# A 36-column gather table in place of the identity in an attention kernel's output transposes

## The chip, the core and the metric

The program runs on one core of one Trainium2 chip. The metric is the device time of one execution in microseconds (us). The core has TensorE (PE in the rows, its weight loads as PEld), VectorE (DVE), ScalarE (ACT), GpSimd (POOL) and SyncE (SP, which here only issues transfers). They run side by side and wait for one another by semaphores.

## The reference, cut to what matters

Four sequences of 256 tokens with 128 features pass through a conditioned linear layer, causal attention with 16 heads of 8 features, a mixture of experts (two of eight experts and a shared one) and a quantised output layer. The change lies in the attention, between the softmax and the output projection:

```
scores = einsum('bhqd,bhkd->bhqk', Q, K) / sqrt(8); masked where k > q
attn   = softmax(scores, axis=-1)
out    = einsum('bhqk,bhkd->bhqd', attn, V)     # 16 heads x 8 features
out    = out.transpose(0, 2, 1, 3).reshape(B, S, D)
x      = x + out @ Wo
```

The kernel takes the division of the softmax to the end. The values of each head carry a ninth column of ones, so that the weighted sum gives, with the 8 unnormalised features, the sum of the exponentials. It divides by that sum after a transpose that puts tokens on partitions.

## The kernel before, in words

The code is written by hand for each engine; an engine executes its list strictly in the order of the program, and nothing plans the order at run time. The loop on TensorE runs over the sequences b = 0 to 3. For each there are two stages. In the first, the experts of sequence b-1 run (`unit` and `down`, lines 818 and 854), mixed with the first scores of sequence b whose row maxima VectorE needs (`fill`, lines 876 and 879). In the second, `phase2(b)` (line 254) gives the order: 16 heads in four groups of four. For each head `score` issues three bf16 matmuls (lines 908, 909, 911) into one of three banks; ScalarE takes the exponential of them (line 485); a score may be written when the exponential three heads before is done. For each group j, `weigh` (line 926, "pv") multiplies the probabilities with the values of four heads, which lie side by side in the output as 4 x 32 partitions: 8 features, one sum, 23 rows of zeros. VectorE copies that [128, 256] result from PSUM (`raw`, line 642, `oT_raw`). `group_transpose` (line 931, "otr") then turns its two halves of 128 tokens around with `pe.transpose` against the 128 x 128 identity in float32, into one bank, `OTOK`. VectorE reads the sums there, takes reciprocals (line 647) and multiplies (two instructions of line 649) into `o_tok`. After the fourth group `project` transposes `o_tok` (line 949), multiplies with Wo (line 957), and VectorE adds the input (lines 661 to 664); with that the experts of sequence b can begin.

On TensorE the transposes of group j stand behind the second score of group j+1, for j = 0 and 1; those of group 2 stand behind the first scores of the next sequence (`fill` 0 and 1), in front of pv 3, and those of group 3 behind `fill` 2. In the last sequence there are no such fills.

Each group of transposes waits for VectorE's copy (`oraw_ready`), and for the reading of the group before (`otok_ready`), since all write the same bank. SyncE's queue begins with eight loads of inputs and constants and the shared expert's weights, in the order of line 302.

Of the kernel before, what the change touches and what calls it, by code (L numbers as in the profile page):

```python
# [30 lines left out]
B, S, D = 4, 256, 128  # L31
H, DK = 16, 8
G = 8
I = 512
QT = S // 128
# [2 lines left out]
UNITS = (TOPK + 1) * C  # L38
W3 = 2 * I + C * D
HC = 32  # L40
ROUND = 1.5 * 2.0 ** 23
QMAX, EPS = 127.0, 1e-8
MASKED = -1e30
# [21 lines left out]
MAXIMA = ((4,), (5, 6), (7,), (8, 9), (10,), (11,))  # L65


def build(nc, cond, xT, cw, cmask, cbias, attn_w, experts, shared, fw, fbias, rope, identity, masks,
          out):
    with ExitStack() as ctx:  # L70
        def sb(name, shape, dt=F32):
            return ctx.enter_context(nc.sbuf_tensor(name, shape, dt))

        def sem(name):
            return ctx.enter_context(nc.semaphore(name))
# [14 lines left out]
        rope_sb = sb("rope_sb", [128, 2, S])  # L90
        ident = sb("ident", [128, 128])
        ident_bf = sb("ident_bf", [128, 128], BF16)
        mask_sb = sb("mask_sb", [128, 2, 1, 128], BF16)
        ones = sb("ones", [128, 128])
        zeros = sb("zeros", [128, 1])
# [23 lines left out]
        kst = sb("kst", [ROWS_M, SLOTS, H, S], BF16)  # L119
        val = sb("val", [128, SLOTS, QT, H, HC])  # L120
        nmax = sb("nmax", [128, QT, H])
# [4 lines left out]
        oT_raw = sb("oT_raw", [128, 2, S])  # L126
# [25 lines left out]
        OTOK, OTT, WO = bank[5], bank[5], bank[7]  # L152
# [4 lines left out]


        ld = {n: sem("ld_" + n) for n in ("y", "x", "cw", "cmask", "cbias", "aw", "shared", "fw", "fb",
                                          "rope", "ident", "mask", "x_rest")}  # L160
        expert_in = [sem(f"expert_in{k}") for k in range(TOPK)]
        stacked = [sem(f"stacked{i}") for i in range(SLOTS)]
        pads_ready = [sem(f"pads_ready{i}") for i in range(SLOTS)]
# [61 lines left out]
        def at_least(eng, s, n):  # L225

            if n > 0:
                eng.wait_ge(s, n)
# [53 lines left out]
        def stack_rows(eng, b, qk, part, done):  # L282

            dst, rows = ((qst, Q_PARTS), (kst, K_PARTS))[qk]
            for r in range(len(rows)):
                if rows[r] == part:
                    eng.dma_start(dst[r:ROWS:STEP, b % SLOTS, :, :], parts[:, b % 2, part, qk, :])\
                        .then_inc(done, 16)
# [11 lines left out]
        @block.sync  # L300
        def _(sp):
            for name, dst, src in (("cw", cw_sb[:], cw), ("x", xT_sb[:, 0:S], xT[:, 0:S]), ("rope", rope_sb[:], rope),
                                   ("mask", mask_sb[:], masks), ("ident", ident[:], identity),
                                   ("fw", fw_sb[:], fw), ("fb", fb_sb[:], fbias),
                                   ("x_rest", xT_sb[:, S:B * S], xT[:, S:B * S])):
                sp.dma_start(dst, src).then_inc(ld[name], 16)
            sp.dma_start(shared_sb[:], shared).then_inc(ld["shared"], 16)
            sp.wait_ge(topi_ready, 1)

            def stack(b):  # L310
                at_least(sp, score_done, H * (b - AHEAD))
                sp.wait_ge(pads_ready[b % SLOTS], 2)
                sp.wait_ge(kones_ready, b % SLOTS + 1)
                for part in range(3):
                    sp.wait_ge(parts_ready, 3 * b + part + 1)
                    stack_rows(nc.sync, b, 0, part, stacked[b % SLOTS])
                    if b > 0:
                        stack_rows(nc.sync, b, 1, part, stacked[b % SLOTS])

            def load_expert(b, k):  # L320

                at_least(sp, mix_done, UNITS * (b - 1) + C * (k + 1) if b else 0)
                e = sp.value_load(top_i[0:1, b, k:k + 1], min_val=0, max_val=G - 1)
                sp.dma_start(expert_sb[k][:], experts[bass.ds(e, 1), :, :].rearrange("e p n -> (e p) n"))\
                    .then_inc(expert_in[k], 16)

            def store(b):
                sp.wait_ge(res_ready, b + 1)
                sp.dma_start(out[b], res[:]).then_inc(stored, 16)

            stack(0)
            sp.wait_ge(k0_stacked, 16 * K0_DMAS)
            load_expert(0, 0)
            load_expert(0, 1)
            stack(1)
            stack(2)
            load_expert(1, 0)
            load_expert(1, 1)
            store(0)
            stack(3)  # L340
            for b in range(2, B):
                load_expert(b, 0)
                load_expert(b, 1)
                store(b - 1)
            store(B - 1)
            sp.wait_ge(stored, 16 * B)
# [198 lines left out]
        def _(dve):  # L545
            n = [0]

            def link(ins):

                n[0] += 1  # L550
                ins.then_inc(dve_step, 1)
                dve.wait_ge(dve_step, n[0])
# [18 lines left out]
            def quantized_weight():  # L571
# [7 lines left out]
                link(nc.vector.tensor_scalar(wq[:, 0], fw_sb[:], wstat[:, 2:3], QMAX, ALU.mult, ALU.min))  # L579
                link(nc.vector.tensor_scalar(wq[:, 1], wq[:, 0], -QMAX - 1.0, ROUND, ALU.max, ALU.add))  # L580
                nc.vector.tensor_scalar(wq_bf[:], wq[:, 1], -ROUND, None, ALU.add).then_inc(wqbf_ready, 1)

# [60 lines left out]

            def normalize(b, j):
                dve.wait_ge(otr_done, 4 * b + j + 1)
                src = OTOK[:, 0:S].rearrange("p (t h c) -> p t h c", t=QT, h=4)
                link(nc.vector.reciprocal(den[:, j % 2].unsqueeze(3), src[:, :, :, DK:DK + 1]))
                for t in range(QT):
                    ins = nc.vector.tensor_tensor(o_tok[:, t, 4 * j:4 * j + 4, :], src[:, t, :, 0:DK],
                                                  den[:, j % 2, t].unsqueeze(2).to_broadcast([128, 4, DK]), ALU.mult)  # L650
                ins.then_inc(otok_ready, 1)
# [14 lines left out]
            def quantize(b):  # L666
# [10 lines left out]
                for t in range(QT):  # L677
                    link(nc.vector.tensor_scalar(q_tok[:, 0, t], y[:, t], qstat[:, 2, t:t + 1], QMAX,
                                                 ALU.mult, ALU.min))
                link(nc.vector.tensor_scalar(q_tok[:, 1], q_tok[:, 0], -QMAX - 1.0, ROUND, ALU.max, ALU.add))  # L680
                nc.vector.tensor_scalar(q_bf[:], q_tok[:, 1], -ROUND, None, ALU.add).then_inc(q_ready, 1)
                dve.wait_ge(x1tok_done, b + 1)
# [44 lines left out]
            for b in range(B + 1):  # L727
# [26 lines left out]
                for what, i in phase2(b):  # L754
                    if what == "pv":
                        raw(b, i)
                        if i == H // 4 - 1 and b < B - 1:
                            row_max(b + 1, 0)
                    elif what == "otr":
                        normalize(b, i)  # L760
                    elif what == "qtr":
                        q_transposed(b - 1)
                    elif what == "ffn":
                        finish(b - 1)
# [3 lines left out]
        def _(pe):  # L768
# [161 lines left out]

            def group_transpose(b, j):
                pe.wait_ge(oraw_ready, 4 * b + j + 1)
                if j == 0:
                    pe.wait_ge(val_ready, min(b + AHEAD + 1, B))
                else:
                    pe.wait_ge(otok_ready, 4 * b + j)
                for t in range(QT):
                    ins = pe.transpose(OTOK[:, 128 * t:128 * t + 128],  # L938
                                       oT_raw[:, j % 2, 128 * t:128 * t + 128], ident[:])
                ins.then_inc(otr_done, 1)  # L940

            def project(b):
# [56 lines left out]
            for b in range(B + 1):  # L999
# [33 lines left out]
                for what, i in phase2(b):  # L1033
                    if what == "score":
                        score(b, i)
                    elif what == "pv":
                        weigh(b, i)
                    elif what == "otr":
                        group_transpose(b, i)
                    elif what == "qtr":  # L1040
                        q_transpose(b - 1)
                    elif what == "ffn":
                        output_layer(b - 1)
                    elif what == "early":
                        fill(b + 1, i)
                    elif what == "maxima":
                        maxima(b, i)
# [56 lines left out]
```

## Time and profile before

| | us |
|---|---|
| median of three runs | 184.75 (184.71 to 188.26) |
| profiled execution | 185.99 |
| its span, first to last instruction | 184.1 |
| TensorE busy with matmuls | 157.5 (86%) |
| VectorE busy | 121.9 (66%) |
| ScalarE busy | 79.2 (43%) |

The rows further down come from the profiled execution; times in them count from the start of its span. About 1.9 us of its time lie outside the span, and it is 1.24 us above the median of the runs. A matmul's recorded time runs from its start to its modelled end, and successive matmuls overlap, so the distance between starts tells what one costs.

### The profile page before, as it was taken

Reading aid. Unit: us, or ns where it says so; the run is one execution under the profiler, and the core shown is the slowest. Engines: PE = TensorE matmul, PEld = TensorE weight load, DVE = VectorE, ACT = ScalarE, POOL = GpSimd, SP = SyncE. Lnnn points to the kernel's source line nnn. Section 1 sums busy time; section 2 is a strip of 40 time slices with the busy share of each in tenths; the row PEclk is TensorE's granted clock in tenths of the full one; section 3 lists DMA queues with packets and bytes.
Section 4 is the critical chain, followed back from the end, with each engine's and each line's share of the span. In section 5 each row is a group of like instructions: output and inputs, shape, how many; then the busy total and the mean of one; then the engine's idle time right before and its main releaser. Section 6 shows DMA issues by size and latency. Waiting matters only on the chain.

```text
span 184.1 us, 3660 instructions
## 1 busy us (share of the span) xinstructions
PE 157.5 (86%) x1345; PEld 127.1 (69%) x1345; DVE 121.9 (66%) x304; ACT 79.2 (43%) x158; POOL 60.8 (33%) x52
## 2 busy tenths in 40 slices
PE   7647997856999999967999998999999699789951
PEld 7626984743665998934659987665899566579940
DVE  6959969694358983694599842748985266444363
ACT  4961021216570234862712337873223767623300
POOL 8991299992039400591050005005000500500000
PEclk9995899697899999996999999999999999999995
DMA  5910428610000335300132144010004500100000
GB/s 173 333 81 0 117 59 266 205 44 6 0 2 15 89 88 180 152 0 0 43 92 73 22 167 162 0 34 0 4 3 168 176 5 0 32 0 0 0 4 28
DMA packets 10866, 13.00 MB, mean 71 GB/s; under 512 B 1056, under 2 KB 9184, under 8 KB 10848
## 3 DMA queue, kind: packets, MB, share of 16 engines
q1 hardware_dynamic: 9248, 11.93, 20.1%
q10 hardware_dynamic: 1599, 0.84, 1.7%
q8 instruction: 11, 0.18, 0.4%
q14 instruction: 8, 0.06, 0.1%
HBM read 9.00 MB, written 0.52 MB: 52 GB/s over the span
## 4 chain that ended last, share of the span: by engine, by line
PE 64%; DVE 17%; POOL 7%; DMA 6%; issue 3%; ACT 1%; ACTq 0%; DVEq 0%; POOLq 0%
PE bank L818 16%; PE bank L854 10%; PE bank L926 7%; DMA qst<-nmT 6%; PE bank L807 5%; DVE nmax L621 5%; PE bank L908 5%; PE bank L909 3%; PE bank L879 3%; PE bank L876 3%; POOL kst L390 3%; PE bank L938 2%; PE bank L911 2%; PE bank L787 2%; POOL val L394 1%
## 5 line engine op out<-in xcount | busy, mean ns | idle before, releaser
L407 POOL TENSOR_TENSOR w_lo<-expert,w_hi 128x1024 fp32r<-128x1024 f32 x8 | 18.8, 2353 | 89.6 <-ACT w_hi L495 89.5
L472 ACT ACTIVATE gact<-bank 128x256 f32<-128x256 f32 x48 | 18.4, 384 | 49.2 <-PE bank L818 47.6
L485 ACT ACTIVATE probs<-bank 128x384 f32<-128x384 f32 x64 | 28.0, 494 | 15.7 <-PE bank L911 14.6
L621 DVE TENSOR_REDUCE nmax<-bank 128x2 f32<-128x512 f32 (+1 forms) x48 | 31.5, 682 | 2.9 <-PE bank L879 2.9
L818 PE MATMUL bank<-x_hi,w_hi 128*128 128x256 f32 x96 | 31.2, 327 | 1.8 <-ACT gact L472 1.1
L818 PE MATMUL bank<-x_lo,w_hi 128*128 128x256 f32 x96 | 26.8, 285 | 0.2
L818 PE MATMUL bank<-x_hi,w_lo 128*128 128x256 f32 x96 | 26.7, 280 | 0.0
L908 PE MATMUL bank<-mask_sb,ident_bf 128*128 128x256 bf16 x64 | 18.5, 290 | 3.9 <-DMA qst<-nmT 2.5
L612 DVE SCALAR_TENSOR_TENSOR act_<-bank,gate_w,gact 128x256 f32<-128x256 f32 x32 | 15.4, 482 | 8.6 <-ACT gact L472 8.4
L818 PEld LDWEIGHTS bank<-x_hi,w_hi 128*128 128x128 f32 x96 | 18.1, 189 | 4.1 <-ACT gact L472 1.7
L854 PE MATMUL bank<-expert,act_ 128*128 128x128 f32 x128 | 19.5, 274 | 0.0
L807 PE MATMUL bank<-ones 128*128 128x128 f32 x116 | 18.3, 323 | 1.0 <-POOL ones L387 1.0
L807 PEld LDWEIGHTS bank<-ones 128*128 128x128 f32 x116 | 17.9, 238 | 1.3 <-POOL ones L387 1.0
L879 PE MATMUL bank<-kst,qst 72*128 72x256 bf16 (+1 forms) x128 | 18.7, 250 | 0.0
L909 PE MATMUL bank<-qst,kst 75*128 75x256 bf16 x64 | 18.4, 288 | 0.0
L818 PEld LDWEIGHTS bank<-x_lo,w_hi 128*128 128x128 f32 x96 | 17.7, 188 | 1.0 <-DVE x_lo L664 1.0
L818 PEld LDWEIGHTS bank<-x_hi,w_lo 128*128 128x128 f32 x96 | 18.2, 190 | 0.0
L854 PEld LDWEIGHTS bank<-expert,act_ 128*128 128x128 f32 x128 | 17.1, 191 | 0.0
L876 PE MATMUL bank<-mask_sb,ident_bf 128*128 128x256 bf16 (+1 forms) x48 | 15.2, 317 | 1.0 <-DVE nmax L621 0.5
L926 PE MATMUL bank<-probs,val 128*32 128x256 f32 (+1 forms) x256 | 15.0, 356 | 0.1
L615 DVE TENSOR_TENSOR act_<-bank,gact 128x256 f32<-128x256 f32 x16 | 6.8, 425 | 12.2 <-ACT gact L472 10.7
L911 PE MATMUL bank<-qst,kst 75*128 75x128 bf16 x64 | 14.5, 226 | 0.0
(123 smaller groups left out, 258.3 us busy)
## 6 DMA issues: line engine op xcount, KB each, us to landing
expert<-in_experts SPq DMA_DIRECT2D x8, 768.0 KB, 4.5
qst<-parts SPq DMA_DIRECT2D x24, 64.0 KB
kst<-parts SPq DMA_DIRECT2D x18, 64.0 KB
shared_sb<-in_shared SPq DMA_DIRECT2D x1, 768.0 KB, 6.4
cw_sb<-in_cw SPq DMA_DIRECT2D x1, 512.0 KB, 3.5
out<-res SPq DMA_DIRECT2D x4, 128.0 KB, 1.9
xT_sb<-in_xT SPq DMA_DIRECT2D x1, 384.0 KB, 5.0
kst<-parts ACTq DMA_DIRECT2D x6, 64.0 KB
```

The source lines that it names most:

```text
L407: nc.gpsimd.tensor_tensor(w_lo[:, k], w[:, 0:2 * I], w_hi[:, k].bitcast(F32), ALU.subtract)\
L472: nc.scalar.activation(gact[:, u % 2], GATE[:, 0:S], ACT.Gelu_apprx_tanh).then_inc(gelu_ready, 1)
L485: nc.scalar.activation(probs[:, h % PSLOTS], ST_BANK[h % 3][:, 0:384], ACT.Exp, scale=ISQ).then_inc(exp_ready, 1)
L621: nc.vector.tensor_reduce(nmax[:, t, first:first + heads], S_BANK[f % 4][:].rearrange("p (h k) -> p h k", h=heads), AX.X, ALU.max, negate= ...
L807: pe.matmul(IDLE[:, 0:128], ones[:], ones[:], start=True, stop=True)
L818: return pe.matmul(dst[:, 0:S], w[:, k, col:col + 128], x[:], start=start, stop=stop)
L854: ins = pe.matmul(MIX[:, 128 * t:128 * t + 128], act_[:, u % 2, 128 * t:128 * t + 128], w[:, 2 * I + 128 * c:2 * I + 128 * c + 128], start ...
L876: pe.matmul(dst[:, :, 128 * t:128 * t + 128], ident_bf[:], mask_sb[:, 0].to_broadcast([128, heads, 128]), start=True, stop=False, skip_gro ...
L879: ins = pe.matmul(dst[:, i, :], qst[0:ROWS, b % SLOTS, first + i, 128 * t:128 * t + 128], kst[0:ROWS, b % SLOTS, first + i, 0:128 * (t + 1 ...
L908: pe.matmul(diag, ident_bf[:], mask_sb[:, 1].to_broadcast([128, 2, 128]), start=True, stop=False, skip_group_check=True)
L909: pe.matmul(dst[:, 0:S], kst[0:ROWS_M, b % SLOTS, h, 0:128], qst[0:ROWS_M, b % SLOTS, h, :], start=False, stop=False, skip_group_check=True)
L926: ins = pe.matmul(OT_BANK[j % 2][32 * i:32 * i + 32, lo:S], val[:, b % SLOTS, t, h, :], probs[:, h % PSLOTS, S * t:S * t + S - lo], start= ...
```

## The change

The identity as moving operand of the transposes is replaced with a table of 36 of its columns, those of the rows that hold features and sums (9 of each 32). The table is a new input that SyncE loads. The operation is no longer `pe.transpose` but an ordinary float32 matmul with `start` and `stop`; its output for each half is 36 columns wide instead of 128, and VectorE reads it with a stride of 9 columns per head instead of 32. Data type, counts and order of all other instructions stay.

```diff
+GATHERED = 4 * (DK + 1)
...
+        gather_sb = sb("gather_sb", [128, 4, DK + 1])
...
                                    ("fw", fw_sb[:], fw), ("fb", fb_sb[:], fbias),
+                                   ("gather", gather_sb[:], gather),
                                    ("x_rest", xT_sb[:, S:B * S], xT[:, S:B * S])):
...
             def normalize(b, j):
                 dve.wait_ge(otr_done, 4 * b + j + 1)
-                src = OTOK[:, 0:S].rearrange("p (t h c) -> p t h c", t=QT, h=4)
+                src = OTOK[:, 0:QT * GATHERED].rearrange("p (t h c) -> p t h c", t=QT, h=4)
...
             def group_transpose(b, j):
                 pe.wait_ge(oraw_ready, 4 * b + j + 1)
+                if b == 0 and j == 0:
+                    pe.wait_ge(ld["gather"], 16)
...
                 for t in range(QT):
-                    ins = pe.transpose(OTOK[:, 128 * t:128 * t + 128],
-                                       oT_raw[:, j % 2, 128 * t:128 * t + 128], ident[:])
+                    ins = pe.matmul(OTOK[:, GATHERED * t:GATHERED * (t + 1)], oT_raw[:, j % 2, 128 * t:128 * t + 128],
+                                    gather_sb[:].rearrange("p h c -> p (h c)"), start=True, stop=True)
                 ins.then_inc(otr_done, 1)
...
+        "gather": np.eye(128, dtype=np.float32).reshape(128, 4, HC)[:, :, 0:DK + 1],
```

TensorE's list around the first group of transposes, before (`oT_raw` is the stationary operand, the name in front of it the moving one):

```order
L911 MATMUL bank<-qst,kst 128x128
L938 MATMUL bank<-ident,oT_raw 128x128 [waits val_ready,oraw_ready]
L938 MATMUL bank<-ident,oT_raw 128x128
L908 MATMUL bank<-mask_sb,ident_bf 128x2x128 [waits exp_ready]
L909 MATMUL bank<-qst,kst 128x256
```

The same place with the change; three lines are added above it, and five for the two instructions themselves:

```order
L914 MATMUL bank<-qst,kst 128x128
L943 MATMUL bank<-gather_sb,oT_raw 128x36 [waits val_ready,ld_gather,oraw_ready]
L943 MATMUL bank<-gather_sb,oT_raw 128x36
L911 MATMUL bank<-mask_sb,ident_bf 128x2x128 [waits exp_ready]
L912 MATMUL bank<-qst,kst 128x256
```

Nothing has moved there; the two instructions have another moving operand and width, and the first of all waits for the table too.

SyncE's list of loads at the start of the program, with the change:

```order
L309 DMA ident<-in_identity 128x128
L309 DMA fw_sb<-in_fw 128x128
L309 DMA fb_sb<-in_fbias 128x128
L309 DMA gather_sb<-in_gather 128x36
L309 DMA xT_sb<-in_xT 128x768
L310 DMA shared_sb<-in_shared 128x1536
```

The table's load stands ahead of the inputs of sequences 1 to 3 and of the shared expert's weights, which move back by one place.

## Rows read from the trace of the kernel before

**Rows 1.** The page: span, busy time (share) x instructions, chain's shares by engine.

```profile
span 184.1 us, 3660 instructions
PE 157.5 (86%) x1345; PEld 127.1 (69%) x1345; DVE 121.9 (66%) x304; ACT 79.2 (43%) x158; POOL 60.8 (33%) x52
PE 64%; DVE 17%; POOL 7%; DMA 6%; issue 3%; ACT 1%; ACTq 0%; DVEq 0%; POOLq 0%
```

**Rows 2.** Timeline, second stage of sequence 2: start, duration, engine, line, operation [idle before].

```profile
119.34 0.86 PE L926 MATMUL bank<-probs,val 128*32 128x256 f32 x16
...
120.62 1.76 ACT L485 ACTIVATE probs<-bank 128x384 f32<-128x384 f32 x4 [0.68 <-PE bank L911]
...
121.78 0.86 PE L926 MATMUL bank<-probs,val 128*32 128x256 f32 x16
```

**Rows 3.** Timeline, one group of transposes between two scores, sequence 0.

```profile
47.50 0.22 PE L911 MATMUL bank<-qst,kst 75*128 75x128 bf16 x1
47.51 0.20 PEld L938 LDWEIGHTS bank<-ident,oT_raw 128*128 128x128 f32 x2
47.56 0.40 PE L938 MATMUL bank<-ident,oT_raw 128*128 128x128 f32 x2
47.68 0.10 PEld L908 LDWEIGHTS bank<-mask_sb,ident_bf 128*128 128x128 bf16 x1
47.79 0.27 PE L908 MATMUL bank<-mask_sb,ident_bf 128*128 128x256 bf16 x1
```

**Rows 4.** Groups by line and shape: name, shapes, count | busy us, mean ns.

```profile
L938 PE MATMUL bank<-ident,oT_raw 128*128 128x128 f32 x32 | 7.0, 302 | 3.3 <-DVE oT_raw L642 3.3
L957 PE MATMUL bank<-oT,aw 128*128 128x256 f32 x8 | 2.8, 431 | 0.1
L854 PEld LDWEIGHTS bank<-shared_sb,act_ 128*128 128x128 f32 x64 | 8.4, 191 | 0.5 <-DVE act_ L615 0.3
L938 PEld LDWEIGHTS bank<-ident,oT_raw 128*128 128x128 f32 x32 | 3.4, 146 | 5.2 <-DVE oT_raw L642 4.5
```

**Rows 5.** Timeline, four float32 passes behind a score; the load rows are two narrow windows.

```profile
77.04 0.22 PE L911 MATMUL bank<-qst,kst 75*128 75x128 bf16 x1
77.04 0.19 PEld L854 LDWEIGHTS bank<-shared_sb,act_ 128*128 128x128 f32 x1
77.04 0.30 PEld L854 LDWEIGHTS bank<-shared_sb,act_ 128*128 128x128 f32 x2
77.10 0.66 PE L854 MATMUL bank<-shared_sb,act_ 128*128 128x128 f32 x4
77.60 0.27 PE L908 MATMUL bank<-mask_sb,ident_bf 128*128 128x256 bf16 x1
```

**Rows 6.** Timeline, sequence 3: the third and the fourth group.

```profile
156.49 0.49 ACT L485 ACTIVATE probs<-bank 128x384 f32<-128x384 f32 x1 [0.68 <-PE bank L911]
156.61 0.20 PEld L938 LDWEIGHTS bank<-ident,oT_raw 128*128 128x128 f32 x2 [0.39 <-DVE oT_raw L642]
157.09 0.62 PEld L926 LDWEIGHTS bank<-probs,val 128*32 128x32 f32 x16 [0.28 <-issue]
158.51 0.20 PEld L938 LDWEIGHTS bank<-ident,oT_raw 128*128 128x128 f32 x2 [0.81 <-DVE oT_raw L642]
158.52 0.44 PE L938 MATMUL bank<-ident,oT_raw 128*128 128x128 f32 x2 [0.54 <-DVE oT_raw L642]
158.99 0.21 DVE L647 RECIPROCAL den<-bank 128x8 f32<-128x8 f32 x1 [0.53 <-PE bank L938]
```

**Rows 7.** Timeline, the start: SyncE's queue, and the first users of its loads.

```profile
4.04 0.43 SPq L306 DMA_DIRECT2D xT_sb<-in_xT  x1
4.52 0.43 SPq L307 DMA_DIRECT2D shared_sb<-in_shared  x1
14.87 1.19 PE L776 MATMUL bank<-xT_sb,wbT 128*128 128x256 f32 x2 [1.38 <-POOL wbT L358]
24.31 1.06 ACT L513 ACTIVATE w_hi<-shared_sb 128x1024 fp32r<-128x1024 f32 x1 [4.32 <-POOL parts L369]
```

**Rows 8.** DMA issues: transfer, queue, count, KB, us to landing.

```profile
shared_sb<-in_shared SPq DMA_DIRECT2D x1, 768.0 KB, 6.4
xT_sb<-in_xT SPq DMA_DIRECT2D x1, 384.0 KB, 5.0
ident<-in_identity SPq DMA_DIRECT2D x1, 64.0 KB, 5.3
```

**Rows 9.** Stretches: bounds, length, busy (instructions) per engine, granted clock, DMA share, GB/s.

```profile
81.30:83.80 2.50, 0.00 (x0) 0.00 (x0) 2.47 (x4) 0.61 (x2) 2.25 (x3) 1.00 0.00 0
84.70:88.00 3.30, 3.30 (x28) 1.86 (x26) 0.82 (x4) 1.58 (x4) 0.00 (x0) 0.50 0.00 0
```

More of the change, by code:

```diff
@@ L65, with build @@
 MAXIMA = ((4,), (5, 6), (7,), (8, 9), (10,), (11,))
-def build(nc, cond, xT, cw, cmask, cbias, attn_w, experts, shared, fw, fbias, rope, identity, masks,
+def build(nc, cond, xT, cw, cmask, cbias, attn_w, experts, shared, fw, fbias, rope, identity, masks, gather,
           out):
@@ L159, in build @@
         ld = {n: sem("ld_" + n) for n in ("y", "x", "cw", "cmask", "cbias", "aw", "shared", "fw", "fb",
-                                          "rope", "ident", "mask", "x_rest")}
+                                          "rope", "ident", "mask", "x_rest", "gather")}
         expert_in = [sem(f"expert_in{k}") for k in range(TOPK)]
```

## The prediction

> **What bounds the kernel now.** I read the page first, then the timeline of the stages with transposes, then the groups by line, and last the stretches with their granted clock. The page says that TensorE is busy for 157.5 of 184.1 us and holds 64% of the chain that ended last, VectorE 17% [rows 1]. This is a share of the whole; the change touches the second stage of each sequence, so I read that stage. One round of a group there, from pv to pv, takes 121.78 - 119.34 = 2.44 us [rows 2]. In it ScalarE does four exponentials in 1.76 us and sits idle for 0.68 us until a score arrives [rows 2]; TensorE goes from one matmul to the next without such a wait. So in this stage TensorE's own list sets the pace, and what the list gains or loses shows in the time almost in full: the experts behind it begin when the last group has been projected, and nothing there has a clock of its own that could absorb a shift (the transfers, copies and splits that follow start on semaphores which shift too).
>
> **What a transpose costs now.** Two transposes stand between a score's last matmul at 47.50 and the next score's first at 47.79, 0.29 us [rows 3]. Without them the distance is what that last matmul itself takes, 0.06 (47.50 to 47.56, where the first transpose starts) [rows 3], so a pair costs 0.23 us. There are 32 records for 4 x 4 x 2 = 32 transposes [rows 4]: each runs as one record, one load and one matmul. Its loads are short: one takes 146 ns in the mean, two together 0.20 us, so behind an idle engine the second load begins 0.05 to 0.06 after the first [rows 4, 6].
>
> **What an ordinary float32 matmul costs.** The four output projections with Wo, of the same float32 type, leave 8 records [rows 4]: a float32 matmul is two passes, each with its own load. So the change puts four passes where two were. What does one of them cost with 36 columns? The matmul itself shrinks, but the load does not: the stationary operand is still 128 x 128. Rows 5 show the load alone setting the pace. Four passes of an expert's down product stand behind a score's last matmul at 77.04, which covers only 0.06 us; one load takes 0.19, two together 0.30, so the second begins 0.11 us after the first, and not 0.06. [...] I take **0.11 us per pass**.
>
> That gives, for the place of rows 3: first load at 47.51 as now, last pass free to start at 47.51 + 4 x 0.11 = 47.95, the bf16 load behind it about as long as the short cover, 0.06, next score at 48.01 instead of 47.79: **+0.21**, rounded down for the hundredths in the starts. Bounds: below, nothing is paid behind the fourth load, 0.44 - 0.29 = +0.15. Above, four passes of 128 columns as measured: 77.04 to 77.60 is 0.56, against 0.29, +0.27 [rows 3, 5]; 36 columns can't be dearer than 128. A gain is excluded by the load's 0.11, unless rival 1 holds. I take +0.21, as it is built from the same load with the shorter matmul.
>
> A rule of the Trainium skill speaks against this change: "Perfetto Trace Analysis", section "Transposes", says to use the transpose for what is logically one, and no standard matmul, because it skips arithmetic. What this kernel's rows add is where the difference lies: one pass with a load of 0.146 against two with 0.191 each [rows 4]. By the rule the time goes up, and the rows' sum agrees in sign.
>
> **The sum over 16 groups.** In sequences 0 to 2, all four groups stand in front of further work of TensorE: 12. The first group of sequence 1 comes after a wait for VectorE's copy that leaves TensorE idle from 81.30 to 83.80 [rows 9]; the extra passes follow that wait and are paid too. In sequence 3 the first two groups stand between scores as elsewhere: 14 groups x 0.21 = 2.94 us. The third group of sequence 3 starts at 156.61, and pv 3 behind it at 157.09, when the last exponential, 156.49 + 0.49 = 156.98, is through [rows 6]; four passes end at 156.61 + 0.44 = 157.05, so between 0 and 0.1 is paid: 0.05. The fourth group of sequence 3 is a matter of latency: its loads begin at 158.51, its last result is there at 158.52 + 0.44 = 158.96, and the reciprocal starts at 158.99 [rows 6]. With four passes the last matmul starts at 158.95 and takes between 0.16 and 0.27: 128 columns of bf16 take 0.22 and 256 take 0.27 [rows 3], so 36 float32 columns, at two steps each, about 0.19. The reciprocal starts near 159.17: +0.18. Together **2.94 + 0.05 + 0.18 = 3.17 us**; bounds 14 x 0.15 + 0 + 0.15 = 2.25 and 14 x 0.27 + 0.1 + 0.27 = 4.15.
>
> The fourth groups of sequences 0 to 2 are followed by two fills, and then by a transpose that needs VectorE's products: both arms move by about the same 0.2, so neither takes over from the other.
>
> **What else is edited.** VectorE's reciprocal and two products per group read the same 8 and 32 values per partition, at another stride in PSUM: 0. Bounds for that can only come from their duration, 0.21 for the reciprocal [rows 6], and I see nothing that changes with the stride. The table's load is one more issue of 0.43 us on SyncE, ahead of the inputs of sequences 1 to 3 and the shared weights [rows 7]. The former are issued at 4.04 and land 5.0 later, at 9.0, and are used at 14.87, when GpSimd's weight is ready; the latter land at 4.52 + 6.4 = 10.9 and are used at 24.31 [rows 7, 8]. Both have over 5 us of cover for 0.5; without cover it would cost that 0.5 once. The table itself, like the identity, lands some 5.3 us after its issue [rows 8], long before the first use at 47.5, and the added wait on it, and what is queued behind it on TensorE, pays nothing.
>
> So the profiled execution, 185.99 us with 1.9 outside the span, would become 189.2. It was 1.24 above the median of the runs; on the median's scale the forecast is 184.75 + 3.17 = **187.9 us**, with 187.0 to 188.9 by the bounds. That is 1.7% slower. A measurement of this kernel can tell about 2% from no change, here 3.7 us, so 188.4 is the border.
>
> **Rivals.**
>
> 1. *The streamed columns set the price.* The loads go ahead under earlier work, and a pass costs what its columns cost. A pass of 128 columns takes about 0.11 [rows 5], 36 of them 0.03; four take 0.12 where a pair takes 0.23 now, -0.11 in 15 groups, -1.6: **183.1**. For it: the load of a running stream of 128 columns is hidden wholly. Against it: the 0.11 between loads behind a cover of 0.06 [rows 5]. 7%. The skill's "TensorE: Matmul & The Clock Gate", section "Back-to-back issue gap", lists about 60 cycles for anything from 1 to 64 columns, and by that the four passes would be nearly this cheap; it says beside it that in pairs of load and matmul both set the spacing, which is the row's side.
>
> 2. *The change doesn't do what I say of its passes.* The matmul with 36 columns runs as one record like the transpose: two loads of 0.11 and a short matmul against 0.23, no change, **184.8** (the median as it is). Against it: 8 records for 4 matmuls [rows 4]. 3%.
>
> 3. *Something beside the load is paid per pass, and it is slower by over 2%.* The place is the same two instructions. If a pass takes 0.118 us or more, 4 x 0.008 more per group, or the step to the next score costs as much as in the 128-column row, 14 groups add 0.5 and the border is passed; at the +0.27 of rows 5 it is 14 x 0.27 + 0.1 + 0.27 = 4.15, **188.9**. For it: that is the one group of four float32 passes that the trace has in this place. Against it: its last matmul still streams 128 columns, 36 would not. 17%.
>
> 4. *The clock.* After the idle 2.5 us the granted clock is 0.50, the 1.2 GHz level, from 84.7 to 88.0, where TensorE is busy throughout [rows 9]. Such a stretch costs half its length, 1.7 us. The shift may change whether this one comes, or bring another: **186.2** or **189.6**. For it: the idle stretch moves by 0.8 us. Against it: it keeps its length, and its causes on VectorE are untouched. 5% each.
>
> **How the numbers follow.** The forecast has the remaining 63%, mostly within 187.3 and 188.5. The range from 186.2 to 188.9 holds nearly all of it, most of rival 3 and half of rival 4: a little over 8 in 10; rivals 1 and 2 and the slow side of 4 stay outside. Slower by over 2%: 5% of rival 4, 14 of rival 3, 3 of the forecast, 22%. Faster by over 2% would need more than -3.7 us, which not even rival 1 gives: 1%. Within 2%: 77%.
>
> **What the changed profile would show.** The two-record form: 64 records of the line instead of 32, with loads near 0.19 instead of 0.14. The load pace: loads of one group 0.11 apart. The cost of a group: from a score's last matmul to the next score's first 0.50 instead of 0.29. The round from pv to pv of rows 2: 2.65 instead of 2.44, with ScalarE's idle time grown by the same 0.2. VectorE's lines with unchanged durations. Loads 0.06 apart, or 32 records, would make me wrong to the fast side; 0.12 or more, or a second stretch at the lower clock, to the slow side. If the groups show 0.50 but the total moves by much less, the work behind them had slack that I took for none.

## The result, and the profile after

The changed kernel takes **191.66 us** (median of four executions, 190.62 to 194.55); the kernel before, timed beside it, 184.93. The ratio is 1.035 with a 95% interval of 1.025 to 1.045; like every ratio here it leaves out the slow executions, those over 1.5% above their kernel's fastest (of the kernel before 13 of the 57 timed beside the experiments, 187.1 to 188.1 us at a mean granted clock of 0.93, where the others have 0.94), so a ratio can differ from that of the medians. The forecast was 187.9 with a range of 186.2 to 188.9, so the time lies outside it, on the slow side. The profiled execution took 192.58, 0.92 above the median, and its span is 190.8 against 184.1: 6.7 us to explain, where the sum had 3.17.

The page of the changed kernel: span, busy times, granted clock in 40 slices, and the chain's shares.

```profile
span 190.8 us, 3725 instructions
PE 164.7 (86%) x1377; PEld 133.5 (70%) x1377; DVE 123.3 (65%) x304; ACT 79.4 (42%) x158; POOL 60.7 (32%) x52
PEclk9955899985699999998599999999999999999996
PE 66%; DVE 17%; DMA 5%; ACT 5%; issue 4%; ACTq 1%; DVEq 0%
```

Against [rows 1] TensorE has 32 more matmuls and 32 more loads and is busy 7.2 us longer, while its share of the span is unchanged. The clock's row (tenths of full speed) drops to 5 at two places after the start, and I come back to that.

First the transposes themselves. All records of the line, loads and matmuls (smallest/median/largest ns, first and last start):

```profile
L943 PEld LDWEIGHTS bank<-gather_sb,oT_raw x64: 186/192/337, 47.3 to 165.5; 128*128 128x128 f32 x64
L943 PE MATMUL bank<-gather_sb,oT_raw x64: 250/279/408, 47.4 to 165.5; 128*128 128x36 f32 x64
```

64 records, two per matmul, with loads of 0.192 as [rows 4] let expect for ordinary float32. One group between two scores in sequence 2, where the clock is full: the timeline before (first fence) and with the change (second).

```profile
120.64 0.22 PE L911 MATMUL bank<-qst,kst 75*128 75x128 bf16 x1
120.75 0.44 PE L938 MATMUL bank<-ident,oT_raw 128*128 128x128 f32 x2
121.02 0.27 PE L908 MATMUL bank<-mask_sb,ident_bf 128*128 128x256 bf16 x1
```

```profile
125.01 0.86 PE L929 MATMUL bank<-probs,val 128*32 128x256 f32 x16
...
126.31 0.22 PE L914 MATMUL bank<-qst,kst 75*128 75x128 bf16 x1
126.42 0.64 PE L943 MATMUL bank<-gather_sb,oT_raw 128*128 128x36 f32 x4
126.89 0.28 PE L911 MATMUL bank<-mask_sb,ident_bf 128*128 128x256 bf16 x1
...
127.65 0.75 PE L929 MATMUL bank<-probs,val 128*32 128x256 f32 x12
```

From score to score it is now 126.89 - 126.31 = 0.58 instead of 121.02 - 120.64 = 0.38: +0.20. The round from pv to pv is 127.65 - 125.01 = 2.64 instead of the 2.44 of [rows 2].

Then the stages. The table takes the start of the first and the last pv of each sequence and the start of its experts from both profiles:

| stretch (us) | before | after | difference |
|---|---|---|---|
| start to first pv, sequence 0 | 45.46 | 44.94 | -0.52 |
| first to last pv, sequences 0 / 1 / 2 / 3 | 7.59 / 11.46 / 7.28 / 6.78 | 10.24 / 13.51 / 7.88 / 7.24 | **+2.65 / +2.05** / +0.60 / +0.46 |
| last pv to experts, four times | 4.63 to 4.65 | 4.83 to 4.84 | 4 x 0.20 |
| experts of 0 to first pv of 1 | 22.08 | 22.87 | **+0.79** |
| experts of 1 and of 2 to the next pv | 21.04, 21.51 | 21.14, 21.39 | +0.10, -0.12 |
| experts of 3 to the end | 22.37 | 22.25 | -0.12 |

Sequences 2 and 3 behave as forecast: 0.60 + 0.46 + 2 x 0.20 = 1.46. If sequences 0 and 1 are given 0.60 each for their passes as well, which experiment 1 bears out, all 16 groups come to 3 x 0.60 + 0.46 + 4 x 0.20 = **3.06**. Three things stand beside that: 2.05 in sequence 0 and 1.45 in sequence 1 beyond their passes, and 0.79 at the experts of sequence 0.

**The clock.** Stretches after the change (busy per engine with count in the order PE, PEld, DVE, ACT, POOL, then the granted clock, the DMA's share, GB/s):

```profile
44.60:47.80 3.20, 3.20 (x27) 1.81 (x26) 0.43 (x1) 1.52 (x4) 0.00 (x0) 0.50 0.02 5
48.00:51.20 3.20, 3.20 (x27) 1.81 (x27) 0.69 (x4) 1.14 (x3) 0.00 (x0) 0.50 0.00 0
88.90:92.10 3.20, 3.20 (x25) 2.52 (x18) 1.03 (x5) 1.30 (x3) 0.00 (x0) 0.50 0.02 5
92.40:95.50 3.10, 3.10 (x26) 1.72 (x26) 1.05 (x3) 1.38 (x3) 0.00 (x0) 0.50 0.21 63
123.00:126.00 3.00, 3.00 (x47) 2.11 (x37) 1.48 (x7) 1.84 (x5) 0.00 (x0) 1.00 0.03 5
```

and two of the kernel before, which follow the same idle times:

```profile
47.20:50.50 3.30, 3.30 (x42) 2.47 (x41) 1.36 (x6) 2.45 (x6) 0.00 (x0) 1.00 0.00 0
88.20:91.40 3.20, 3.20 (x44) 2.04 (x45) 1.91 (x8) 2.31 (x6) 0.00 (x0) 1.00 0.16 46
```

At a granted clock of 0.50, the 1.2 GHz level, TensorE is busy throughout and starts 27 matmuls in 3.2 us; at 1.00, 44. In sequence 0 the changed kernel stays at that level from 41.05 to 51.29, where the kernel before has it from 43.71 to 47.12; in sequence 1 from 88.83 to 95.66 instead of 84.67 to 88.08. In sequence 0 the stretch begins ahead of the first changed instruction, which starts at 47.42, so the new matmuls did not bring it on. The 0.52 gained at the start belongs here too: the kernel before has such a stretch from 33.47 to 36.88, ahead of its first pv, and the changed kernel has none there. Over all profiles without added matmuls, those of the experiments below too, the first pv comes at 45.43 to 45.55 with such a stretch (five) and at 44.83 to 44.94 without (three); `after_again`, where it is twice as long, has 45.06.

**A meeting of two engines.** VectorE's timeline at the first sequence's residual, before and after; GpSimd's row follows each.

```profile
57.99 0.42 DVE L664 TENSOR_TENSOR x_lo<-x1T,x_hi 128x256 fp32r<-128x256 f32 x1
58.16 1.27 POOL L371 TENSOR_TENSOR rest<-roped,parts 128x512 f32<-128x512 f32 x1
```

```profile
60.33 1.20 DVE L667 TENSOR_TENSOR x_lo<-x1T,x_hi 128x256 fp32r<-128x256 f32 x1
60.09 1.16 POOL L374 TENSOR_TENSOR rest<-roped,parts 128x512 f32<-128x512 f32 x1
```

The subtraction on which the experts' second pass waits takes 1.20 instead of 0.42. Before, VectorE begins 0.17 ahead of GpSimd; now GpSimd has begun 0.24 ahead. The Trainium skill, "SBUF — State Buffer", section "Who interferes with whom", says that a VectorE instruction with both inputs in SBUF contends with a GpSimd instruction that reads SBUF, and that the order of issue decides which of them blocks. The two rows agree: 60.09 + 1.16 = 61.25 is when GpSimd is through, and VectorE ends only at 61.53.

### The profile page after: what moved, and what is told of

It reads as the page before. It is cut to its first block, busy times and chain, and to the rows that moved or that the text cites. A ratio compares the mean times of both kernels' runs of the same rounds, so it can differ in the third digit from the quotient of the medians.

```text
span 190.8 us, 3725 instructions
## 1 busy us (share of the span) xinstructions
PE 164.7 (86%) x1377; PEld 133.5 (70%) x1377; DVE 123.3 (65%) x304; ACT 79.4 (42%) x158; POOL 60.7 (32%) x52
## 4 chain that ended last, share of the span: by engine, by line
PE 66%; DVE 17%; DMA 5%; ACT 5%; issue 4%; ACTq 1%; DVEq 0%
PE bank L821 15%; PE bank L857 10%; PE bank L929 7%; DMA qst<-nmT 5%; DVE nmax L624 5%; PE bank L911 5%; PE bank L943 5%; PE bank L810 4%; PE bank L912 4%; PE bank L882 3%; PE bank L879 3%; PE bank L790 3%; ACT qst L446 2%; PE bank L914 2%; DVE x_lo L667 1%
## 5 line engine op out<-in xcount | busy, mean ns | idle before, releaser
L911 PE MATMUL bank<-mask_sb,ident_bf 128*128 128x256 bf16 x64 | 19.6, 306 | 5.6 <-DMA qst<-nmT 4.4
L912 PE MATMUL bank<-qst,kst 75*128 75x256 bf16 x64 | 19.6, 305 | 0.0
L911 PEld LDWEIGHTS bank<-mask_sb,ident_bf 128*128 128x128 bf16 x64 | 7.4, 116 | 12.1 <-ACT probs L488 5.1
L929 PE MATMUL bank<-probs,val 128*32 128x256 f32 (+1 forms) x256 | 15.8, 371 | 0.0
L914 PE MATMUL bank<-qst,kst 75*128 75x128 bf16 x64 | 15.2, 237 | 0.0
```

The lines of the kernel that those rows point to most:

```text
L911: pe.matmul(diag, ident_bf[:], mask_sb[:, 1].to_broadcast([128, 2, 128]), start=True, stop=False, skip_group_check=True)
L912: pe.matmul(dst[:, 0:S], kst[0:ROWS_M, b % SLOTS, h, 0:128], qst[0:ROWS_M, b % SLOTS, h, :], start=False, stop=False, skip_group_check=True)
L914: pe.matmul(dst[:, S:S + 128], kst[0:ROWS_M, b % SLOTS, h, 128:256], qst[0:ROWS_M, b % SLOTS, h, 128:256], start=False, stop=True, skip_gr ...
L929: ins = pe.matmul(OT_BANK[j % 2][32 * i:32 * i + 32, lo:S], val[:, b % SLOTS, t, h, :], probs[:, h % PSLOTS, S * t:S * t + S - lo], start= ...
```

## The experiments

**1. The clock filled in, without and with the change.** `keep_warm(n)` issues n matmuls of a tile of ones whose results nobody reads (idle matmuls below); they stand where TensorE waits in the second stages of sequences 0 and 1. `b_warm` is the kernel before with this edit, `a_warm` the changed kernel with it.

```diff
+                if b == 0:
+                    keep_warm(3)
                 for what, i in phase2(b):
                     if what == "score":
+                        if b == 0 and i == 3:
+                            keep_warm(4)
...
                     elif what == "otr":
+                        if b == 1 and i == 0:
+                            keep_warm(10)
...
                     elif what == "maxima":
+                        keep_warm(3)
```

> The kernel before with constant matmuls added where TensorE sits idle in the second stage of sequences 0 and 1: 3 before the first score, 3 before the second transpose of the maxima, 4 before the fourth score of sequence 0, and 10 before the first group of transposes of sequence 1. Theory clock (the half speed stretches after those idle times are what the changed kernel lost beyond its passes): the stretches near 44 and 85 us shrink or go, each worth about 1.5 us, minus up to 0.8 for added matmuls that don't fit the gaps: 181 to 183.5 us. Theory other (the loss beyond the passes is a new wait, not the clock): 184.5 to 186, no gain.

> The changed kernel with the same constant matmuls at the same four places. Theory clock: without the half speed stretches only the passes remain, so it lies 3.0 to 3.5 us above the kernel before with the same matmuls, near 185 us, and its trace has no stretch at half clock in the second stages. Theory other: it stays about 6 us above that kernel, near 190.

`b_warm` takes 182.18 (182.04 to 182.32), a ratio of 0.985 (0.980 to 0.990) to the kernel before: met, and below both kernels. `a_warm` takes 187.73 (186.45 to 188.18), 1.014 (1.006 to 1.022). The stretches, of `b_warm` and then of `a_warm`:

```profile
44.30:51.20 6.90, 6.90 (x92) 4.65 (x91) 2.27 (x9) 5.17 (x13) 0.00 (x0) 1.00 0.00 1
80.00:88.00 8.00, 7.69 (x93) 5.61 (x95) 4.91 (x16) 3.92 (x10) 1.77 (x2) 1.00 0.06 18
```

```profile
45.30:52.80 7.50, 7.50 (x99) 5.39 (x98) 2.27 (x9) 5.38 (x13) 0.00 (x0) 1.00 0.00 1
83.00:91.00 8.00, 7.67 (x91) 5.78 (x90) 4.54 (x15) 3.85 (x9) 1.38 (x2) 1.00 0.06 18
```

Full clock in these stretches, yet the two kernels differ by 5.55: more than the 3.0 to 3.5 of the clock theory, and near the 6 of the other. `a_warm` also has a stretch at 0.50 from 40.73 to 44.14, early in the second stage of sequence 0, where the clock theory expected none. By stages the spans (180.3 and 185.6) differ by 3.03 in the passes, 0.79 at the experts of sequence 0, 1.00 ahead of the first pv and 0.57 spread over the rest. From first to last pv sequences 0 and 1 now take 6.94 and 9.99 in `b_warm`, 7.53 and 10.60 in `a_warm`: 0.6 more each, as in sequence 2. So from the first pv on the excess of sequences 0 and 1 goes with the half-speed stretches, and the passes cost 3.0 in all. Of the 1.00 at the start, 0.74 is there at the first score already (39.44 against 38.70), which waits for a transfer (`qst<-nmT`); whether it belongs to the change was open until experiment 6.

**2. The form without the narrow table.** `wide` keeps the 128-column identity and replaces only the operation.

```diff
-                    ins = pe.transpose(OTOK[:, 128 * t:128 * t + 128],
-                                       oT_raw[:, j % 2, 128 * t:128 * t + 128], ident[:])
+                    ins = pe.matmul(OTOK[:, 128 * t:128 * t + 128], oT_raw[:, j % 2, 128 * t:128 * t + 128],
+                                    ident[:], start=True, stop=True)
```

> The kernel before with ordinary float32 matmuls against the whole 128 column identity, so four passes of 128 columns in place of two transposes. Each group should cost 0.27 us more than before on TensorE, 4.0 us in all. Theory clock, with the narrow passes as its cause: 128 columns keep the array as busy as any float32 pass, the clock rises when it did before, and the total is 188.5 to 189.5, below the changed kernel's 191. Theory passes alone (the price per pass was too small): 191 or more. Theory chance (the clock's stretches fall as they like): anywhere between 188 and 193, with the trace's stretches at half clock telling how much.

Measured 191.02 (190.78 to 191.44), 1.033 (1.027 to 1.038). One of its groups:

```profile
124.72 0.22 PE L911 MATMUL bank<-qst,kst 75*128 75x128 bf16 x1
124.82 0.71 PE L938 MATMUL bank<-ident,oT_raw 128*128 128x128 f32 x4
125.37 0.27 PE L908 MATMUL bank<-mask_sb,ident_bf 128*128 128x256 bf16 x1
```

0.65 from score to score: +0.27 over the transposes, the prediction's upper bound from [rows 5]. The narrow table gives 0.07 of it back per group. So a group costs what was expected, and the total lies above the 188.5 to 189.5 that the theory of narrow passes gave: the half-speed stretch of sequence 1 is the long one here too (84.55 to 91.38), and the subtraction takes 1.06. The slowdown therefore needs neither the table, nor its load, nor the stride; all three parts of it are there without them.

**3. One pass instead of two.** `f32r36` is the changed kernel with both operands of its matmuls in the one-pass float32 type, to which the unnormalised outputs are rounded; `f32r128` does so with the 128-column identity; `f32r36_warm` is `f32r36` with the fills of experiment 1.

```diff
+        gather_r = sb("gather_r", [128, 4, DK + 1], F32R)
-        oT_raw = sb("oT_raw", [128, 2, S])
+        oT_raw = sb("oT_raw", [128, 2, S], F32R)
...
+                if b == 0 and j == 0:
+                    dve.wait_ge(ld["gather"], 16)
+                    link(nc.vector.tensor_copy(gather_r[:], gather_sb[:]))
...
                     ins = pe.matmul(OTOK[:, GATHERED * t:GATHERED * (t + 1)], oT_raw[:, j % 2, 128 * t:128 * t + 128],
-                                    gather_sb[:].rearrange("p h c -> p (h c)"), start=True, stop=True)
+                                    gather_r[:].rearrange("p h c -> p (h c)"), start=True, stop=True)
```

> The changed kernel with its 36 column matmuls in the one pass form of float32 (the unnormalised outputs and the table are rounded to it, so the outputs differ a little): two loads and two matmuls per group. The loads take 0.11 us each, so a group takes about what the two transposes took, 0.28 against 0.29. Theory load: 185 us, no change against the kernel before. Theory clock, with narrow passes as its cause: 1 to 4 us above that although no group is longer. If a load of this form is no bound, a group takes 0.15 and the total falls to 182.5 to 183.5.

> The one pass matmuls of 36 columns with the same added constant matmuls as the two kernels with filled gaps. The group's cost on TensorE equals that of the transposes, so with the clock held up nothing should be left of the 4 us by which the one pass kernel lay above the kernel before. Theory clock: within 0.5 us of the kernel before with filled gaps (182.2), no half speed in the second stages. Theory other (something else in the 36 column form costs time): 184 or more.

> The one pass form of float32 with the whole 128 column identity as moving operand, without added matmuls (the unnormalised outputs are rounded to that form). The loads, 0.11 each, pace it like the 36 column one, so a group takes the same time; only the columns streamed differ. Theory columns (fewer streamed columns are why the clock stays low longer): the share of the granted clock is that of the kernel before, near 0.94, and the time 184.5 to 185.5. Theory form (any matmul in place of a transpose does it): clock near 0.915 and 187 to 190 as with 36 columns.

`f32r36` takes 189.11 (187.12 to 189.96), 1.024 (1.017 to 1.031). One group of it:

```profile
121.75 0.22 PE L918 MATMUL bank<-qst,kst 75*128 75x128 bf16 x1
121.86 0.40 PE L947 MATMUL bank<-gather_r,oT_raw 128*128 128x36 f32 x2
122.10 0.28 PE L915 MATMUL bank<-mask_sb,ident_bf 128*128 128x256 bf16 x1
```

0.35 from score to score, even a little below the 0.38 of the transposes: the second pass is the whole price of a group. Its stages are those of the kernel before up to the first pv of sequence 1, with the same 2.5 us of idle TensorE ahead of its first group; then the clock parts them:

```profile
81.30:83.80 2.50, 0.00 (x0) 0.00 (x0) 2.46 (x4) 0.59 (x2) 2.22 (x3) 1.00 0.00 0
84.80:88.00 3.20, 3.20 (x27) 1.91 (x26) 0.65 (x3) 1.57 (x4) 0.00 (x0) 0.50 0.00 0
88.20:91.40 3.20, 3.20 (x28) 1.75 (x26) 1.80 (x7) 0.98 (x2) 0.00 (x0) 0.50 0.16 46
```

From 88.20 the kernel before runs at 1.00 (above); this one stays at 0.50 until 91.54. `f32r36_warm`, with full clock in both these stages, takes 182.78 (181.96 to 183.54), 0.6 above the 182.2 of `b_warm` where 0.5 had been allowed; in its profile a stretch at 0.50 in sequence 3 (156.47 to 159.88) takes 0.7. Repeated, it met its expectation (experiment 6). So once the clock is held up, nothing that sets `f32r36` above the kernel before is left. `f32r128` takes 186.91 (184.56 to 190.12), with a ratio of 1.003 (0.999 to 1.006), and in its profile sequence 1 has no half speed at all. It looked as though the width decided; the repetition said otherwise.

**4. Repeated on another chip, and the load alone.** `f32r36_again`, `f32r128_again` and `after_again` are the kernels named; `load_only` is the kernel before with the table's load and the wait for it.

```diff
+                                   ("gather", gather_sb[:], gather),
...
+                if b == 0 and j == 0:
+                    pe.wait_ge(ld["gather"], 16)
```

> The one pass form with 36 columns again, now on one chip with its 128 column twin, since each was compared with the kernel before on another chip. Theory columns: 187 to 189.5 us and a granted clock of 0.91 to 0.93 over the execution, 2 to 4 us above the twin. Theory form: both alike.

> The one pass form with 128 columns again. Theory columns: as the kernel before within 1 us, granted clock 0.935 to 0.96. Theory form: as the 36 column twin, 187 or more.

> The changed kernel on the same chip. Passes 3.05 us and the meeting of VectorE and GpSimd 0.8 give 188.8 to 189.2 against a kernel before of 185; what lies above that should go with a granted clock below that kernel's: 190.5 to 192.5 at 0.92 to 0.936.

> The kernel before with the table's load in SyncE's queue and the first group's wait for it, and the transposes as they were. Theory: the load is covered by 5 us, no change, within 0.5 us of the kernel before. Rival (the shifted loads move the start, and with it the clock): 1 us or more of difference.

`f32r36_again`: 188.6 (185.14 to 190.27), 1.003 (0.999 to 1.008). Its twelve executions fall apart by the granted clock: five of 185.1 to 186.8 at 0.932 to 0.955, which alone enter the ratio, and seven of 188.2 to 190.3 at 0.911 to 0.932, among them the profiled one. `f32r128_again`: 188.11 (185.96 to 190.56), 1.012 (1.004 to 1.019). `after_again`: 193.37 (192.47 to 195.34), 1.046 (1.039 to 1.053), above the 190.5 to 192.5 expected, at a granted clock of 0.912 to 0.920. `load_only`: 185.4 (184.77 to 187.18), 1.001 (0.998 to 1.004), so the load and its wait cost nothing. The width does not separate the two one-pass kernels: each has its better and its worse run. What the profiles show of the length of the half-speed stretches in the second stages:

| kernel | sequence 0 | sequence 1 |
|---|---|---|
| before; load_only | 3.4; 3.4 | 3.4; 3.4 |
| wide | 3.4 | 6.8 |
| f32r36; f32r36_again | 3.4; 10.2 | 6.8; 6.8 |
| f32r128; f32r128_again | 6.8; 6.8 | 0; 6.8 |
| after; after_again | 10.2; 10.2 | 6.8; 6.8 |

Where the transposes are kept the stretch is short in both profiles; where ordinary matmuls stand in their place it is longer in six of seven profiles of sequence 1, though not in `f32r128`, and in sequence 0 `wide` and `f32r36` have the short one too. Neither profile with transposes is of an execution near 188 us at 0.928, so how often the stretch is short with them is not known. Why it comes out longer, and whether the matmuls are the reason, is not settled by these runs; that it is longer in both profiles of the changed kernel, and that with the idle time filled both stages run at full clock from the first pv on, is measured.

**5. The meeting with GpSimd, taken out and brought in.** `a_warm_pool` is `a_warm` with GpSimd's split waiting until VectorE has its subtraction; `b_warm_pad` is `b_warm` with one idle matmul ahead of each group, a shift without any change of the transposes.

```diff
                 pool.wait_ge(roped_ready, b + 1)
+                if b == 2:
+                    pool.wait_ge(x1_lo_ready, 1)
```

```diff
+                keep_warm(1)
                 for t in range(QT):
                     ins = pe.transpose(OTOK[:, 128 * t:128 * t + 128],
```

> The changed kernel with filled gaps, and GpSimd's split of sequence 2 made to wait until VectorE has subtracted the low part of x1 of sequence 0. Theory contention (the later products of VectorE meet GpSimd's subtraction, 0.8 us, once): the subtraction of line 667's kind in sequence 0 takes 0.43 instead of 1.20, and the time falls by 0.8 against the kernel with filled gaps alone, from 187.4 to about 186.6. Rival (that wait is no part of the end's chain, or the later split costs as much again): no change or slower.

> The kernel before with filled gaps and its transposes, and one constant float32 matmul of 128 columns (two passes, 0.21 us) ahead of each group of transposes: the same time taken at the same place, without the change. Theory shift (0.2 us per group and what it sets off are all that is left once the clock is held): 182.2 + 3.2 for the groups + 0.8 for the meeting of VectorE and GpSimd in sequence 0, near 186.2, as the changed kernel with filled gaps. Theory form (the matmul form itself brings the rest): 185.4 or less, without the 0.8.

The same subtraction in `a_warm`, in `a_warm_pool` and in `b_warm_pad`:

```profile
57.95 1.20 DVE L667 TENSOR_TENSOR x_lo<-x1T,x_hi 128x256 fp32r<-128x256 f32 x1
```

```profile
57.59 0.42 DVE L669 TENSOR_TENSOR x_lo<-x1T,x_hi 128x256 fp32r<-128x256 f32 x1
```

```profile
57.84 1.06 DVE L664 TENSOR_TENSOR x_lo<-x1T,x_hi 128x256 fp32r<-128x256 f32 x1
```

`a_warm_pool`: 186.62 (185.97 to 186.97), 1.008 (1.005 to 1.012), as expected, though `a_warm` had been timed on another chip. `b_warm_pad`: 187.43 (187.08 to 188.0), 1.013 (1.008 to 1.018), above the expected 186.2: its pad costs 0.26 per group rather than 0.2, and it brings the meeting as well. So the long subtraction does not come from the form of the transposes; a small shift of TensorE's chain is enough.

**6. The filled kernels side by side.** After experiment 1 the filled kernels differed by 5.55, and passes and meeting made only 3.8 of it. The four were run again on one chip.

> The same kernel as the first b_warm, now on one chip with the three below. Both theories: 182.0 to 182.5.

> The same kernel as the first a_warm. Theory 'passes and the subtraction alone': 3.05 + 0.8 to 1.1 above b_warm_again, 186.0 to 186.4; then the 1.4 more of the first a_warm was the late start of that execution. Rival 'something else that lasts': again 5 or more above, 187.2 to 188.

> The same kernel as the first a_warm_pool. Both theories: 0.8 to 1.1 below a_warm_again, since VectorE's subtraction then runs alone. By the first theory that is 185.0 to 185.4, 3.05 above b_warm_again; by the rival 186.2 to 187.

> The same kernel as the first f32r36_warm, with the table's load, the 36 columns and the strided reading of VectorE, but one pass per transpose. If these cost anything that lasts, the rival's 1.4 or part of it shows here: 183 to 183.9. By the first theory 182.0 to 182.6.

`b_warm_again`: 183.15 (182.28 to 184.39), 0.988 (0.984 to 0.992). `a_warm_again`: 186.75 (186.4 to 187.61), 1.007 (1.004 to 1.009). `f32r36_warm_again`: 182.28 (182.06 to 182.74), 0.983 (0.981 to 0.986). `a_warm_again` lies 0.35 above the 186.0 to 186.4 of the first theory, and `b_warm_again` 0.65 above its 182.0 to 182.5. The distance is now 3.60 to `b_warm_again`, and 4.47 to `f32r36_warm_again`, which has the load, the width and the stride but one pass; passes and meeting make 3.8. Between the profiles of `a_warm_again` and `b_warm_again` (spans 185.8 and 181.5) lie 3.00 of passes, 0.81 at the experts of sequence 0, 0.19 at the start and 0.27 elsewhere. So the rival's 5 or more did not come back, and the 1.00 at the start was that of one execution. `f32r36_warm_again` met its 182.0 to 182.6: table and stride cost nothing lasting.

`a_warm_pool_again`: 187.05 (186.17 to 189.07), 1.012 (1.007 to 1.016), no better than `a_warm_again`, where both theories had expected 0.8 to 1.1 less. Its stage from the experts of sequence 0 is shorter by 0.66, but the next group pays 0.38. The row of that group in `a_warm_again`, then in `a_warm_pool_again`:

```profile
84.45 0.64 PE L943 MATMUL bank<-gather_sb,oT_raw 128*128 128x36 f32 x4 [0.31 <-DVE oT_raw L645]
```

```profile
83.38 0.64 PE L945 MATMUL bank<-gather_sb,oT_raw 128*128 128x36 f32 x4 [0.69 <-DVE oT_raw L647]
```

TensorE waits 0.69 for VectorE's copy instead of 0.31. The meeting is real in its stage, but making GpSimd wait mostly moves it; that it could be avoided for a gain of the total is not shown.

## Why the prediction was wrong

**Right: what a group costs.** The two-record form, the load's 0.19 and the price were read correctly: +0.20 measured, +0.21 forecast. The sign named for it, 0.50 from score to score, did not come as such: the place of [rows 3], at 0.29, is a short one, and the four of sequences 2 and 3 have 0.38 before and 0.57 to 0.58 after. The loads begin 0.11 apart as in [rows 5], here too 0.30 for two loads of 0.19. The sum lets the last pass start 4 x 0.11 = 0.44 after the first load; no run shows that: in this group it starts 0.36 after it, 0.03 after its own load, which lasts 0.19. A window of that group's loads:

```profile
126.42 0.30 PEld L943 LDWEIGHTS bank<-gather_sb,oT_raw 128*128 128x128 f32 x2
```

The loads keep this pace with 36 columns, so rival 1 is out; rival 2 is out by the 64 records; rival 3's +0.27 is what `wide` shows, the width that the change does not have.

**Right: the sum of the passes, and sequence 3's ends, one of them by luck.** 3.06 by the stages of sequences 2 and 3, and 3.00 to 3.03 between the filled kernels, against 3.17. The third group of sequence 3 costs 0.06 where 0.05 was forecast. The last costs 0.20 (first load to reciprocal 165.80 - 165.12 = 0.68, against 158.99 - 158.51 = 0.48 in [rows 6]) where 0.18 was forecast, but two errors cancel in that: the last of its four matmuls starts 0.36 after the first load, not 0.44, and its record lasts 0.28, not 0.19.

```profile
165.12 0.64 PE L943 MATMUL bank<-gather_sb,oT_raw 128*128 128x36 f32 x4 [0.55 <-DVE oT_raw L645]
165.80 0.21 DVE L650 RECIPROCAL den<-bank 128x8 f32<-128x8 f32 x1 [0.73 <-PE bank L943]
```

**Right: table and stride at nothing**, by `load_only` and `f32r36_warm_again`.

**Wrong: the clock, the step that failed.** The sum has no term for the clock. Only rival 4 has one, for the single half-speed stretch of [rows 9], at 5% either way, because the idle time ahead of it "keeps its length, and its causes on VectorE are untouched". The idle time did keep its length: TensorE waits 2.60 us for VectorE's copy in the changed kernel, 2.61 before. The stretch doubled all the same. In sequence 0 the profile before had a stretch too (43.71 to 47.12), which the prediction never put into its account, and that one tripled. In the profile this is 2.05 + 1.45 - 0.52 = 3.0 us, as much as all passes together. Rival 4's price, half the length of a stretch, fits sequence 1, where 3.41 more should cost 1.7 and 1.45 came. It is too high for sequence 0, where 6.83 more brought 2.05: from 41.20 to 44.40 TensorE is busy for only 2.08 us and waits for ScalarE in the rest. The chance was wrong, and so was the range: it ends at 188.9, below rival 4's own slow side of 189.6, and even 189.6 holds one longer stretch where two came, and not the meeting.

**Wrong: "nothing there has a clock of its own that could absorb a shift".** It did not absorb one; it did worse. GpSimd's split starts when ScalarE is through with its own work, ahead of the later groups, so it moves by less than VectorE's chain, which all four groups push back: its subtraction by 60.09 - 58.16 = 1.93, VectorE's by 60.33 - 57.99 = 2.34. So VectorE's now starts behind GpSimd's: 0.79, a term that the sum put at nothing. What GpSimd does ahead of the split waits for ScalarE, as the profile before shows:

```profile
53.71 2.35 POOL L407 TENSOR_TENSOR w_lo<-expert,w_hi 128x1024 fp32r<-128x1024 f32 x1 [11.02 <-ACT w_hi L495]
```

The account of the profiled execution is thus 3.06 of passes, 3.0 of clock and 0.79 for the meeting, less 0.14 in the other stages: 6.7. The clock's part varies from one execution to the next, as the spread of `after` (190.62 to 194.55) tells; with the idle time filled the change costs 3.6 to 5.6 by the medians of two chips.

## What to carry to other kernels

Where two engines' work has only a tenth or two between it, price a shift by who starts first afterwards, not by the length of the shift alone. Mark every stretch at half clock in the profile before, not only the one beside the change, and let the range add it to the direct cost. Where TensorE idles ahead of a busy stage, try filling the idle time: here a few idle matmuls gave 1.2 to 1.5%, and no form of these transposes gained anything.

## What had not been expected of the hardware

- With transposes replaced by ordinary matmuls of about the same duration per group (0.35 against 0.38) and the same 2.6 us of idle time ahead, TensorE stayed at 1.2 GHz for 6.8 us instead of 3.4 in the profiles of `f32r36`. Whether the matmuls decide it is open, as one profile of `f32r128` has no such stretch there.
- VectorE's subtraction of 0.42 takes 1.06 to 1.20 when GpSimd's starts first, and a shift of 0.2 per group was enough to turn the order round.
- The narrow moving operand saves 0.07 of 0.27 per group of four float32 passes; the other 0.20 is the loads' pace of 0.11.
